# Self stage of a graph network: VectorE's small operands in a PSUM bank, a new order of rounds on ScalarE and VectorE, and a constant factor folded into the last pass

**Profile.** How to read it: one execution, slowest core, us unless ns; L and a number is a source line. 1 busy time by engine, 2 the same in 40 slices (tenths; PEclk the granted TensorE clock), 3 DMA queues, 4 the chain that set the end, 5 groups by cost and what they waited for, 6 DMA issues and landing times. The chain is left out here.

```text
span 7683.2 us, 113838 instructions
## 1 busy us (share of the span) xinstructions
PE 3085.7 (40%) x14164; PEld 2224.7 (29%) x14164; DVE 4866.2 (63%) x14883; ACT 1224.5 (16%) x3141; POOL 5373.5 (70%) x5181
## 2 busy tenths in 40 slices
PE   6653301111111111111111112138777775788776
PEld 1110001111111111111111111127666664666666
DVE  8966645545445455444554555668888886777798
ACT  0000000000000000000000001224444443444444
POOL 7777777777777777777777777767888887776000
PEclk7655555555555555555555555556666666777787
DMA  4433233333333343343333344544444443554554
GB/s 129 142 98 68 60 64 81 87 76 81 78 85 81 78 85 83 75 85 78 81 85 77 81 91 95 102 97 77 77 78 78 78 77 59 133 135 117 145 142 118
DMA packets 1240097, 697.98 MB, mean 91 GB/s; under 512 B 836746, under 2 KB 1101930, under 8 KB 1239268
## 3 DMA queue, kind: packets, MB, share of 16 engines
q0 software_dynamic: 215680, 193.40, 17.9%
q1 hardware_dynamic: 576559, 340.12, 15.3%
q10 hardware_dynamic: 447478, 161.13, 8.9%
HBM read 409.09 MB, written 304.10 MB: 93 GB/s over the span
## 5 line engine op out<-in xcount | busy, mean ns | idle before, releaser
L689 POOL DMA_INDIRECT got<-run_sums,idx x3528 | 3376.7, 957 | 1096.9 <-issue 1078.6
L1252 DVE TENSOR_TENSOR got<-got,weight 128x256 f32<-128x256 f32 x882 | 376.2, 427 | 1471.8 <-DMA got<-run_sums,idx 1470.4
L1168 DVE SCALAR_TENSOR_TENSOR sums<-sums,same,got 128x64 f32<-128x64 f32 x3528 | 1008.5, 286 | 397.6 <-DVE got L1254 39.4
L1681 PE MATMUL ps<-first_row_t 128*128 128x64 f32 x784 | 270.2, 448 | 1670.4 <-DVE first_row_t L1147 1662.3
L876 ACT ACTIVATE late<-sums,end 128x64 f32<-128x64 f32 x392 | 104.2, 336 | 4924.0 <-DVE sums L1168 4924.0
L1681 PE MATMUL ps<-late,first_row_t 128*128 128x64 f32 x784 | 270.0, 448 | 1299.6 <-DVE first_row_t L1147 1295.9
L758 POOL DMA_INDIRECT aggr_src<-xw,m_add x392 | 652.5, 1665 | 141.4 <-issue 88.5
L1681 PEld LDWEIGHTS ps<-first_row_t 128*128 128x128 f32 x784 | 196.5, 311 | 1744.1 <-DVE first_row_t L1147 1735.8
L1749 PE MATMUL ps<-lo_iota,hi_iota 128*128 128x392 f16 x1568 | 596.0, 389 | 0.0
L1681 PEld LDWEIGHTS ps<-late,first_row_t 128*128 128x128 f32 x784 | 196.4, 311 | 1373.2 <-DVE first_row_t L1147 1369.3
L1765 PEld LDWEIGHTS ps<-mean_h,xw 128*128 128x128 f32 x3136 | 552.4, 239 | 2.1 <-issue 2.0
(11 more groups left out here) (250 smaller groups left out, 7535.3 us busy)
## 6 DMA issues: line engine op xcount, KB each, us to landing
run_sums<-sums SPq DMA_DIRECT2D x882, 128.0 KB, 2.3
got<-run_sums,idx POOLq DMA_INDIRECT x3528
step_dst<-dst_vals ACTq DMA_DIRECT2D x392, 64.0 KB
late<-dst_vals ACTq DMA_DIRECT2D x392, 64.0 KB
dst_x<-step_sum ACTq DMA_DIRECT2D x784, 32.0 KB
aggr_src<-zeros ACTq DMA_DIRECT2D x28, 896.0 KB
totals<-xw SPq DMA_DIRECT2D x196, 128.0 KB, 2.2
src_x<-got SPq DMA_DIRECT2D x14, 896.0 KB, 3.8
```

The lines of the kernel that those rows point to most:

```text
L689: pool.indirect_dma_start(got[b][:, t, :], None, table, OFF(ap=idx[b][:, t:t + 1], axis=0)).then_inc(gathered[b][t // CH], 16)
L1168: V.scalar_tensor_tensor(sums[b][:, t, :], prev, same[:, ds(g * U + t, 1)], rows_s[:, t - c * CH, :], ALU.mult, ALU.add).then_inc(scanned, 1)
L1252: V.tensor_tensor(rows_c, rows_c, bc(step_weight[:, at], D), ALU.mult).then_inc(scaled, 1)
L1681: M(ps_step[h % 2], step_hot[h % 2], step_x[h], start=True, stop=True).then_inc(step_mm, 1)
```

**Starting point.**

- median of 3 runs: 7679.11 us (7678.23 to 7688.36)
- profiled execution, own time: 7685.0 us
- its span: 7683.2 us
- VectorE busy: 4866.2 us (63%)
- GpSimd busy: 5373.5 us (70%)
- TensorE matmul busy: 3085.7 us (40%)
- ScalarE busy: 1224.5 us (16%)
- mean granted TensorE clock: 0.585 of full

**Computes.**

```python
def step(h, _):                          # 10 of these
    msgs = h[src] * edge_weight[:, None]
    agg = segment_sum(msgs, dst, 50000)
    return (1.0 - ALPHA) * agg + ALPHA * x
...
x1 = layernorm(x + propagate(x))         # no gain, eps 1e-5
# mlp: twice layernorm(relu(x @ W + b)) * g + beta, widths 128 and 64, eps 1e-6
h_nodes  = mlp(x1, self_layers)          # "self stage"
messages = mlp(concat(x1[s], e), msg_layers)
aggr     = segment_sum(messages, r, 50000)
out = layernorm(x1 + mlp(h_nodes + eps * h_nodes + aggr, node_layers))
```

**Patch.** For the self stage alone, three constant rows (c0, the gain and the shift of the second layer norm) are copied once into PSUM bank 6, and the sums of rows and the reciprocals of deviations are written to that bank and read from it. The orders of ScalarE's and VectorE's rounds are changed: on ScalarE the small roots stand together at the front and `hidden` stands last, with `squares` a round later; on VectorE the reciprocal and the scaling of the input rows stand behind `add_c0`. The factor 1.1 that multiplied the aggregate or x before the first layer norm is dropped, since 0.9 becomes 0.9/1.1 in the last pass and the epsilon under that norm's root is divided by 1.1 squared.

```diff
+LAST_SHARE = (1.0 - ALPHA) / (1.0 + ALPHA)
...
+        in_psum = ps[6]
+        c0_ps, g1_ps, beta1_ps = (in_psum[:, k * D:(k + 1) * D] for k in range(3))
+        mn_ps, rs2_ps, y_mn_ps, y_rs_ps = (in_psum[:, 3 * D + k * NS * Q:3 * D + (k + 1) * NS * Q] for k in range(4))
...
-                nc.scalar.activation(y_sd, y_v, ACT.Sqrt, bias=eps_out[:, 0:1], scale=1.0 / D).then_inc(ln_act, 1)
+                nc.scalar.activation(y_sd, y_v, ACT.Sqrt, bias=eps_row[:, 0:1], scale=1.0 / D).then_inc(ln_act, 1)
...
# ScalarE
             def self_round(r, b):
-                m = r - 2
-                mlp_first(SELF, m, b)
+                m, o = r - 2, 1 - b
+                mean_squares(SELF, m - 2, b)
+                u_dev(SELF, m - 3)
+                hidden_dev(SELF, m - 2)
+                if live(r - 1, NROUNDS):
+                    row_dev(ROUNDS + r)
+                transposed_rows(SELF, m)
+                squares(SELF, m - 1, o)
+                relu(SELF, m - 2, b)
                 if live(r, NROUNDS):
                     row_squares(ROUNDS + r + 1, e_x[b])
+                u_squares(SELF, m - 2, b)
                 hidden(SELF, m, b)
-                squares(SELF, m, b)
-                if live(r, NROUNDS):
-                    row_dev(ROUNDS + r + 1)
-                u_squares(SELF, m - 2, b)
 ...
-                link(V.tensor_scalar(end9[:, :], same_next[:, :], -(1.0 - ALPHA), 1.0 - ALPHA, ALU.mult, ALU.add))
+                link(V.tensor_scalar(end9[:, :], same_next[:, :], -LAST_SHARE, LAST_SHARE, ALU.mult, ALU.add))
...
# VectorE; row_sums, row_centre, row_rs, row_scale and u_sums, u_rs, norm, gain, bias are changed alike
             def add_c0(net, x, b):
...
-                    V.tensor_tensor(u[b], u[b], rows(c0[m][:, :], NS * Q), ALU.add).then_inc(u_ready, NS)
+                    V.tensor_tensor(u[b], u[b], rows(c0_ps if net is SELF else c0[m][:, :], NS * Q), ALU.add).then_inc(u_ready, NS)
...
-                    V.scalar_tensor_tensor(u[b], bc(mn, D), -1.0 / D, u[b], ALU.mult, ALU.add).then_inc(centred, NS)
+                    V.scalar_tensor_tensor(u[b], bc(mn_ps if net is SELF else mn, D), -1.0 / D, u[b], ALU.mult, ALU.add).then_inc(centred, NS)
...
-                    V.scalar_tensor_tensor(x_in[b][:, 0:Q, :], m_xs[b], 1.0 + ALPHA, x_in[b][:, 0:Q, :], ALU.mult, ALU.add)
+                    V.tensor_tensor(x_in[b][:, 0:Q, :], m_xs[b], x_in[b][:, 0:Q, :], ALU.add)
...
-                    V.scalar_tensor_tensor(e_x[b], e_agg[b], 1.0 + ALPHA, e_got[b][:, :, 0:D], ALU.mult, ALU.add).then_inc(ln_step, 1)
+                    V.tensor_tensor(e_x[b], e_agg[b], e_got[b][:, :, 0:D], ALU.add).then_inc(ln_step, 1)
...
-                if live(r - 1, NROUNDS):
-                    row_rs(at - 1)
+                u_vars(SELF, y, o)
                 hidden_var(SELF, m - 2, b)
-                if live(r - 1, NROUNDS):
-                    row_scale(at - 1, e_x[o])
                 hidden_var_0(SELF, m - 2)
-                u_vars(SELF, y, o)
                 u_rs(SELF, y)
+                norm(SELF, y, o, e_y[o], free)
                 hidden_rs(SELF, m - 2)
-                norm(SELF, y, o, e_y[o], free)
                 scale_hidden(SELF, m - 2, b)
                 gain(SELF, y, e_y[o])
                 add_c0(SELF, m - 2, b)
+                if live(r - 1, NROUNDS):
+                    row_rs(at - 1, y_rs_ps)
+                    row_scale(at - 1, e_x[o], y_rs_ps)
                 node_rows_x(r, b)
                 bias(SELF, y, e_y[o])
                 if live(r, NROUNDS):
-                    row_sums(at, e_x[b])
+                    row_sums(at, e_x[b], y_mn_ps)
                 u_sums(SELF, m - 2, b)
                 if live(r, NROUNDS):
-                    row_centre(at, e_x[b], e_x[b])
+                    row_centre(at, e_x[b], e_x[b], y_mn_ps)
                 u_centre(SELF, m - 2, b)
                 if live(r, NROUNDS):
                     row_vars(at)
 
+            for t, rows_t in ((c0_ps, c0["self"]), (g1_ps, g1["self"]), (beta1_ps, beta1["self"])):
+                link(V.tensor_copy(t, rows_t[:, :]))
```

More of the change, by code:

```diff
@@ L191, in build_program @@
         eps_out = sb("eps_out", [P, 1])
+        eps_row = sb("eps_row", [P, 1])
         zeros = sb("zeros", [P, D])
@@ L1187, in carries @@
                     dve.wait_ge(carry_added, 16 * s)
-                share = 1.0 - ALPHA if isinstance(s, int) and s == K_STEPS - 1 else 1.0
+                share = LAST_SHARE if isinstance(s, int) and s == K_STEPS - 1 else 1.0
                 V.tensor_scalar(carry[:, :], ps[0][:, 0:D], share, None, ALU.mult).then_inc(carry_ready, 1)
@@ L1304, in _, with row_sums, row_centre @@
             V.tensor_tensor(add_row_t[:, :], src_f[:, :], scratch[:, :], ALU.subtract).then_inc(before_kept, 1)
-            def row_sums(at, rows_y):
+            def row_sums(at, rows_y, sums_y=y_mn):
                 dve.wait_ge(ln_step, LN * (at - 1) + 1)
-                V.tensor_reduce(y_mn, rows_y, AX.X, ALU.add).then_inc(ln_step, 1)
-            def row_centre(at, rows_y, outs):
+                V.tensor_reduce(sums_y, rows_y, AX.X, ALU.add).then_inc(ln_step, 1)
+            def row_centre(at, rows_y, outs, sums_y=y_mn):
                 dve.wait_ge(ln_step, LN * (at - 1) + 2)
-                V.scalar_tensor_tensor(outs, bc(y_mn, D), -1.0 / D, rows_y, ALU.mult, ALU.add).then_inc(ln_step, 1)
+                V.scalar_tensor_tensor(outs, bc(sums_y, D), -1.0 / D, rows_y, ALU.mult, ALU.add).then_inc(ln_step, 1)
             def row_vars(at):
@@ L1317, in row_vars, with row_rs, row_scale @@
                 V.tensor_reduce(y_v, y_sq, AX.X, ALU.add).then_inc(ln_step, 1)
-            def row_rs(at):
+            def row_rs(at, rs_y=y_rs):
                 dve.wait_ge(ln_act, 2 * at)
-                V.reciprocal(y_rs, y_sd).then_inc(ln_step, 1)
-            def row_scale(at, rows_y):
+                V.reciprocal(rs_y, y_sd).then_inc(ln_step, 1)
+            def row_scale(at, rows_y, rs_y=y_rs):
                 dve.wait_ge(ln_step, LN * (at - 1) + 5)
-                V.tensor_tensor(rows_y, rows_y, bc(y_rs, D), ALU.mult).then_inc(ln_step, 1)
+                V.tensor_tensor(rows_y, rows_y, bc(rs_y, D), ALU.mult).then_inc(ln_step, 1)
             def hidden_var(net, x, b):
@@ L1359, in u_sums @@
                     dve.wait_ge(relu_ready, n)
-                    V.tensor_reduce(mn, u[b], AX.X, ALU.add).then_inc(mean_sum, NS)
+                    V.tensor_reduce(mn_ps if net is SELF else mn, u[b], AX.X, ALU.add).then_inc(mean_sum, NS)
             def u_centre(net, x, b):
@@ L1375, in u_rs @@
                     dve.wait_ge(sd2_ready, n)
-                    V.reciprocal(rs2, sd2).then_inc(rs2_ready, NS)
+                    V.reciprocal(rs2_ps if net is SELF else rs2, sd2).then_inc(rs2_ready, NS)
             def norm(net, x, b, outs, free):
@@ L1381, in norm @@
                     free()
-                    V.tensor_tensor(outs, u[b], bc(rs2, D), ALU.mult).then_inc(normed, NS)
+                    V.tensor_tensor(outs, u[b], bc(rs2_ps if net is SELF else rs2, D), ALU.mult).then_inc(normed, NS)
             def gain(net, x, outs):
@@ L1386, in gain @@
                     dve.wait_ge(normed, n)
-                    V.tensor_tensor(outs, outs, rows(g1[m][:, :], NS * Q), ALU.mult).then_inc(gained, NS)
+                    V.tensor_tensor(outs, outs, rows(g1_ps if net is SELF else g1[m][:, :], NS * Q), ALU.mult).then_inc(gained, NS)
             def bias(net, x, outs):
@@ L1391, in bias @@
                     dve.wait_ge(gained, n)
-                    V.tensor_tensor(outs, outs, rows(beta1[m][:, :], NS * Q), ALU.add).then_inc(out_ready, NS)
+                    V.tensor_tensor(outs, outs, rows(beta1_ps if net is SELF else beta1[m][:, :], NS * Q), ALU.add).then_inc(out_ready, NS)
             dve.wait_ge(scanned, T * K_STEPS)
             link(V.memset(msum[1], 0.0))
+            link(V.memset(eps_row[:, :], EPS_OUT / (1.0 + ALPHA) ** 2))
             dve.wait_ge(tail_got, 32)
@@ L1418, in edge_rows @@
                     dve.wait_ge(m_got[b], 8 * Q * (r - b + 2))
-                    V.scalar_tensor_tensor(x_in[b][:, 0:Q, :], m_xs[b], 1.0 + ALPHA, x_in[b][:, 0:Q, :], ALU.mult, ALU.add)
+                    V.tensor_tensor(x_in[b][:, 0:Q, :], m_xs[b], x_in[b][:, 0:Q, :], ALU.add)
                     dve.wait_ge(tot_step, Q * (r + 1))
-                    V.scalar_tensor_tensor(x_in[b][:, Q:2 * Q, :], x_in[b][:, Q:2 * Q, :], 1.0 + ALPHA, m_tot[b],
-                                           ALU.mult, ALU.add).then_inc(ln_step, 1)
+                    V.tensor_tensor(x_in[b][:, Q:2 * Q, :], x_in[b][:, Q:2 * Q, :], m_tot[b], ALU.add).then_inc(ln_step, 1)
             def msg_scan(y, b, t):
```

**Estimate beforehand.** The prediction took GpSimd's gathers and VectorE's work with its wait for ScalarE to bound each self-stage round: 1.5 us saved less 0.5 us for TensorE, 49 x 1.0 = 49 us, so 7630 us, range 7602 to 7666 us.

**Effect.** The edit saved 0.86% of the run time.

The changed kernel took 7619.31 us (median of 4 runs, 7612.94 to 7629.95), the one before 7682.3 us on the same chip (4 runs), a ratio of 0.9914 with a 95% interval of 0.9901 to 0.9926: 63 us less. The prediction was 7630 us, and its range of 7602 to 7666 us holds the result.

A forecast was written before the change was run, and what follows sets the result against it.

The forecast's parts named there:

- GpSimd's gathers fill a round, and VectorE's operations with two SBUF inputs hold them up: Self stage: 8 gathers of 1.138 us fill 11.7 us; undisturbed 0.94 us, beside two-SBUF-input VectorE operations 2.04 us.
- The loop between VectorE and ScalarE fills a round too: Self stage: VectorE, busy 8.9 us a round, waits 1.7 us before the input rows' reciprocal for ScalarE's root.
- The idle time that is left: VectorE's self rounds: the new order removes the 1.7 us wait and leaves a wait of about 0.8 us.
- Both limits fall to about 10.2 us: Self stage: GpSimd and VectorE each need about 10.2 us, 1.5 us less a round, at most 75 us over 49 rounds.
- The pause between two gathers: GpSimd in the self stage: 0.30 us beside each 0.94 us gather, so 8 need 9.9 us.
- TensorE, in rounds at the lower clock, takes back 0.5 us a round: Self stage: TensorE, 81% busy, delays ScalarE's mean squares at the lower clock, taking 0.5 us off the 1.5 us gain.
- The rounds of 13 us chained through TensorE: Self stage: low-clock rounds chain through TensorE, ScalarE and VectorE; average round 12.2 us, kernel 7700 us; slower given chance 0.07.
- Dropping the factor and copying the rows costs nothing that can be measured: Self stage: dropping the factor 1.1 changes no duration, and the copies into PSUM cost under 1 us.

**Why the prediction was right, and which term of it was off.**

The cause of the 63 us is that a round of the self stage had two limits of the same length, GpSimd's gathers and the loop between VectorE and ScalarE, and the change shortened both at once. A round, measured as the distance between two of VectorE's sums of input rows, went from 11.75 to 10.43 us, and the stage has 49 rounds. With the new orders alone, operands in SBUF, the kernel gained 25 us (7660.7 against 7685.3 us). With the operands in PSUM alone, in the old orders, it gained nothing (7685.4 us). With both it gained 63 us. Some 38 us appear only when both are done.

- *GpSimd's gathers fill a round, and VectorE's operations with two SBUF inputs hold them up.* Right. Moving rows, sums and reciprocals to PSUM, in the old order, cut the mean gather from 1.138 to 0.956 us. With the new orders alone the gathers took 1.101 us and a round 11.44 us; with half of the gathers left out of that kernel a round took 10.32 us. A gather of 2.04 us in the kernel before began 0.07 us behind the start of one such operation and met a second; they are these two:

```profile
6805.20 0.68 DVE L1313 SCALAR_TENSOR_TENSOR xw<-xw 128x512 f32<-128x512 f32 x1
6805.80 0.69 DVE L1365 SCALAR_TENSOR_TENSOR xw<-xw 128x512 f32<-128x512 f32 x1
```

  A sum over rows, with one SBUF input, ran beside a gather of 0.94 us:

```profile
6804.01 0.68 DVE L1309 TENSOR_REDUCE xw<-xw 128x8 f32<-128x512 f32 x1
6804.02 0.94 POOL L778 DMA_INDIRECT xw<-totals,e_idx  x1 [0.30 <-issue]
```

  The Trainium skill, page "SBUF — State Buffer", section "SBUF: two separate sides", says that VectorE's operations with two SBUF inputs and GpSimd's that read SBUF share one pair of ports under an exclusive lock. The trace agrees where VectorE's operation was already running when the gather began: such a gather ended only behind it, mostly by 0.82 us. Where the gather began first, a lock would make VectorE wait, and there the measurement differs: in the kernel with the new orders alone, a gather that began 0.07 us ahead of such an operation left it at its 0.69 us.
- *The loop between VectorE and ScalarE fills a round too, with 1.7 us of it spent waiting for the root of the input rows.* Right. With half of the gathers left out of the kernel before, a steady round still took 11.74 us, and VectorE still waited 57.6/34 = 1.7 us. In the new order that wait is zero. The idle time that is left makes 1.3 us a round in all (VectorE was busy 350.2 of 400 us, and 49.8 us over 38.4 rounds is 1.3 us), and most of it was there before: 94.0 us idle in 34 rounds, less the wait for the root, is 1.1 us. The prediction named 0.8 us, and its own terms do not meet there: 8.9 us busy and 0.8 us of waiting are 9.7 us, not the 10.2 us that it went by. The 10.2 us fits only if the 1.7 us are taken off the round of 11.76 us, which gives 10.1 us.
- *Both limits fall to about 10.2 us.* Nearly. With the new orders, operands in SBUF and half of the gathers left out, VectorE's loop took 10.32 us; in the changed kernel the gathers took 8 x (0.974 + 0.329) = 10.42 us, and its round 10.43 us. The gathers are thus the longer of the two by 0.1 us, and VectorE waited for them 2.9 us in 38 rounds. The pause between two gathers was taken as 0.30 us from single rows; the mean is 0.33 us, since now and then one of 2.3 us stands among them.
- *TensorE, in rounds at the lower clock, takes back 0.5 us a round, since ScalarE's mean squares wait for its last matmul.* This is the step that failed. ScalarE's mean squares and the relu of the hidden layer, both of which read TensorE's results, 78 each in 400 us, have an idle time of 0.0 us in front of them: ScalarE never waited for TensorE there. TensorE waited for ScalarE instead (68.8 us in the 400 us), and its granted clock rose from a mean of 0.77 to 0.84 (0.83 to 0.85 in the four stretches of 100 us). The forecast had taken a busy share of 81% at the old clock as work that would not fit into a shorter round; but 83% in a round of 10.43 us is 8.6 us, where 82% of 11.75 us had been 9.7 us. The same work took less time. The rounds of 13 us chained through TensorE, which the prediction named as the strongest way to a slower kernel, did not come: between 6,600 and 7,000 us the longest distance between two sums was 11.4 us.
- *Dropping the factor and copying the rows costs nothing that can be measured.* Right: the kernel with PSUM alone holds both, at a ratio of 0.9999.

So the sum was 49 x 1.0 = 49 us, and the steady rounds gave 49 x 1.32 = 65 us. The missing 16 us are the term for TensorE, 0.5 us a round that was not due, less the 0.2 us by which the two limits were put too low. That the second error took back part of the first is luck. Between the first and the last of the sums, filling of the pipeline included, the gain was 60.7 us.

Not settled is a part of the 25 us that the new orders alone gave: the steady rounds explain 49 x 0.31 = 15 us, and a part of the rest lies behind the last input rows (610.1 us from there to the end before, 606.8 us with the orders alone). The remainder has the size by which the start of the stage scatters between profiles in code that is the same (6475.4 to 6490.0 us). Nor were the moves within the two new orders tried one by one, so which of them took the wait for the root away is not shown.

**What to carry to other kernels.**

Where one engine never waits and another engine's own loop adds up to the same round, there are two limits, and removing either alone is worth little or nothing: here the new orders alone gave 25 us and the operands in PSUM alone 0 us, against 63 us together. Leaving out half of one engine's work in a trial separates them, if the steady rounds are read and not the total, since the total also holds the filling of the pipeline (here some 20 us, from waits of 54.4 us that fell to 34.0 us). An engine's busy time at a varying clock is no fixed quantity of work: before taking a share of it off a gain, ask whether anyone in the chain ever waits for it.

**What the runs showed of the hardware.**

- A gather on GpSimd and a VectorE operation with two SBUF inputs do not always hurt each other. In the kernel with the new orders alone this pair overlapped for 0.69 us and neither became longer:

```profile
6808.80 0.94 POOL L783 DMA_INDIRECT xw<-totals,e_idx  x1 [0.30 <-issue]
6808.87 0.69 DVE L1391 TENSOR_TENSOR xw<-xw 128x512 f32<-128x512 f32 x1 [0.21 <-DVE xw L1385]
```

  In these traces the difference lies in which began first. Between 6,600 and 7,000 us of the six profiles (before and changed, new orders alone, PSUM alone, and two with half of the gathers) 342 gathers began at least 0.06 us behind such an operation that ran on for over 0.12 us: 314 of them ended 0.80 to 0.84 us behind it. The other 28, all in the kernel before, met the two operations that subtract the means, one behind the other (L1313 and L1365), and ended 0.8 us behind the second; why that pair held them twice is open. Another 293 gathers met an operation that began at least 0.03 us behind them, and all took 0.94 or 0.95 us.
- VectorE hardly paid. In those 293 cases its operation took at most 0.70 us. Only where both began within 0.05 us of each other was it now and then longer, 0.71 to 0.77 us, and then the gather kept its 0.94 or 0.95 us.
- VectorE takes an operand that is spread to 128x512 elements from PSUM at the same price as from SBUF: 0.68 to 0.69 us either way. The reciprocals that write to PSUM did not become cheaper (0.204 and 0.248 us, against 0.203 us for both before).
- TensorE's granted clock was 0.77 in the rounds before and 0.84 in the changed kernel, at nearly the same busy share (82.5 and 82.7%). With the new orders alone it was 0.80 to 0.82 at a busy share of 77%. What decides it was not tried.
